# A load moved ahead in a queue, a rope sum moved to GpSimd, and a cast moved ahead of two normalisations, in a fused attention and feed-forward kernel

## Chip, cores and metric

One Trainium2 chip, 8 cores, one launch. Each core computes two blocks of 128 query rows and takes part in no exchange with the others. The metric is the device time in microseconds of the slowest core. The kernel before: 403.37 us, median of 3 runs (402.8 to 403.65).

## Reference, cut to what matters

```python
q, k, v = x @ Wq.T, x @ Wk.T, x @ Wv.T          # 32 query heads, 8 key/value heads of 128, 1024 tokens, E = 512
q = q * cos + rotate_half(q) * sin               # rope; k likewise
k, v = repeat(k, 4), repeat(v, 4)                # 4 query heads share one key head
scores = where(abs(i - j) < 128, -inf, q @ k.T / sqrt(128))
x = layernorm(x + (softmax(scores) @ v) @ Wo.T)
weights = sparsemax(x @ W_router.T + b_router)   # 8 experts of rank 16
x = layernorm(x + x @ W_base.T + b_base + ((x @ lora_A) * weights) @ lora_B)
```

All of it in fp32, and every large product is taken as three matmuls of split operands: high x high, high x low, low x high.

## The kernel before

**Tiling.** A core has 2 query blocks (I) and all 1024 tokens of its batch as keys. The work runs over 8 key groups (G), and each group has 2 steps, one for each query block: 16 steps (`STEPS`), numbered s. A step takes 4 heads: scores, masked row maximum, exp, normalisation, the turning of the probabilities, their product with v, and the product with Wo. Steps 1 to 12 (`MOVED_STEPS`) turn the probabilities in two parts: VectorE transposes 32x32 blocks (`turn_blocks`, L1453), and 16 DMAs from SyncE carry the blocks to their places (`move`, L408). Steps 0 and 13 to 15 turn them on TensorE.

**Splitting.** "High" is a cast, mostly on ScalarE (`split_high`, L1143, for weights; `qk_high`, `v_high`, `o_high`). "Low" is a subtraction, raw minus high: of weights on GpSimd (`split`, L464, two instructions), of the first k, q and v on VectorE (`qk_low`, L1403; `v_low`, L1417). Raw weights pass through two staging buffers in the order of `split_order`: load i waits until the split of load i-2 is done (`load`, L390). Loads 2 and 3 are the halves of the first q weights, load 10 is the second half of the first Wo, and load 12 belongs to step 1's work.

**Rope.** Unit r of q or k is one PSUM bank. `times_tables(r)` (L1372) makes one cosine product and two sine products on VectorE; the sine products all go to the one buffer `rope_s`. `rotated(r)` adds the two: on VectorE for units 0 to 5 (L1397), on GpSimd afterwards (L489). Then come `qk_high(r)` on ScalarE and `qk_low(r)`. The tables come in two halves of the tokens; unit 0 needs the first, unit 1 the second, unit 2 (the first of q) both.

**Order.** Every engine has its own program, an order written out by hand, and waits on counting semaphores. At the start VectorE runs L1551 to L1589: x and weight splits, `v_low(0)`, unit 0, `v_low(1)`, `qk_low(0)`, unit 1, unit 2 and so on. GpSimd builds an identity matrix and then splits loads 2 and 3 (L546, L547), then fills the masks. SyncE's queue is L422 to L455: all DMAs of the kernel are issued there, one after the other, and before step s it issues `move(s)` and then the loads up to two ahead. So `move(1)` stands behind load 12, and load 12 waits for the split of load 10. `move` itself waits for the four transposes of its step.

At the end of step 0 ScalarE runs exp(1, 3), the normalisations of heads 2 and 3 of step 1, `o_high(0)`, and then the cast of load 10 (L1240 to L1245).

Of the kernel before, what the change touches and what calls it, by code (L numbers as in the profile page):

```python
# [37 lines left out]
def attention_ffn(nc, xT, x, wq, wk, wv, wo, b_base, b_router, cosT, sinT, edges, inv_ranks, out):  # L38
# [80 lines left out]
    for s in range(STEPS):  # L119
        n, todo = s // 2, []  # L120
# [24 lines left out]
    with ctx:  # L145
# [242 lines left out]
        @block.sync  # L388
        def _(sp):
            def load(i):  # L390
                kind, n, half = split_order[i]
                src = {"wq": wq, "wk": wk, "wv": wv, "wo": wo}[kind]
                src = src[n, half] if kind in ("wq", "wo") else src[n]
                if i >= 2:

                    sp.wait_ge(*split_done(split_order[i - 2]))
                sp.dma_start(stage[i % 2][:, 0:src.shape[1]], src).then_inc(stage_in[i % 2], 16)

            def load_x(i):
                half, cut = X_PIECES[i][0], slice(*X_PIECES[i][1:])  # L400
                sp.dma_start(x_raw[:, half, cut], xT[half][:, cut]).then_inc(xt_in[i], 16)

            def load_tables(half):
                cut = slice(half * BANK, (half + 1) * BANK)
                sp.dma_start(cos_sb[:, cut], cosT[:, cut]).then_inc(tables_in[half], 16)
                sp.dma_start(sin_sb[:, cut], sinT[:, cut]).then_inc(tables_in[half], 16)

            def move(s):  # L408

                sp.wait_ge(blocks_turned, H * (moved_until(s) + 1))  # L410
                if moved_until(s):

                    sp.wait_ge(moved, 16 * BLOCKS * BLOCKS * moved_until(s))
                else:

                    sp.wait_ge(pT_ready, turned_until(s))
                for a, b in itertools.product(range(BLOCKS), repeat=2):
                    rows, to = slice(a * BLOCK, (a + 1) * BLOCK), slice(b * BLOCK, (b + 1) * BLOCK)
                    sp.dma_start(landing(s)[to, a], by_block(s)[rows, b]).then_inc(moved, 16)  # L419


            sp.dma_start(stage[0][:, 0:D], wk[0][:, 0:D]).then_inc(k_chunk_in, 16)  # L422
            load_x(0)
            sp.dma_start(stage[0][:, D:C * D], wk[0][:, D:C * D]).then_inc(stage_in[0], 16)
            for i in range(1, 4):
                load_x(i)
            sp.dma_start(stage[1][:, 0:C * D], wv[0][:, 0:C * D]).then_inc(v_chunks_in, 16)
            sp.dma_start(stage[1][:, C * D:], wv[0][:, C * D:]).then_inc(stage_in[1], 16)
            load_x(4)
            load_x(5)  # L430
            load_tables(0)
            load(2)
            load(3)
            load_tables(1)

            sp.dma_start(p_flat[:, 0:2 * I * P], edges).then_inc(edges_in, 16)
            sp.dma_start(y[:], x.rearrange("a p e -> p a e")).then_inc(y_in, 16)
            for i in range(4, len(start_splits)):
                load(i)
            sp.dma_start(inv_rank[:], inv_ranks.rearrange("(a n) -> a n", a=1).broadcast_to([P, NEXP])).then_inc(consts_in, 16)  # L440
            sp.dma_start(br[:], b_router.rearrange("(a n) -> a n", a=1).broadcast_to([P, NEXP]))\
                .then_inc(consts_in, 16)
            i = len(start_splits)
            loaded_until = len(start_splits)
            for s in range(STEPS):
                if has_moved(s):
                    move(s)
                if s == STEPS - 3:

                    sp.wait_ge(rope_sum, len(rope_order))  # L450
                    sp.dma_start(bb, b_base.rearrange("(a n) -> a n", a=1).broadcast_to([P, E])).then_inc(consts_in, 16)
                until = len(start_splits) + sum(len(todo) for todo in step_splits[:s + 1]) + AHEAD
                for i in range(loaded_until, min(until, len(split_order))):
                    load(i)
                loaded_until = until  # L455
            for i in range(I):
                for a, part in enumerate(PARTS[i]):
                    sp.wait_ge(*((ln2_done, i + 1), (ln2_last, 1))[a])
                    sp.dma_start(out[i][:, part], y[:, i, part]).then_inc(stored, 16)
            sp.wait_ge(stored, 16 * parts_until(I))  # L460

        @block.gpsimd
        def _(pool):
            def split(kind, n, half):  # L464

                hi, lo, _ = weight(kind, n, half)
                src = raw_weights((kind, n, half))
                if (kind, n, half) in high_on_act:
                    pool.wait_ge(w_high, high_on_act.index((kind, n, half)) + 1)
                else:  # L470
                    pool.wait_ge(proj_ready, rope_at[("q", n - 1, half)] + 1)
                    pool.wait_ge(base_summed, half + 1)
                    nc.gpsimd.tensor_scalar(hi, src, 1.0, 1.0, ALU.mult, ALU.mult).then_inc(w_hi_done, 1)
                    pool.wait_ge(w_hi_done, high_on_pool.index((kind, n, half)) + 1)
                a = lo.shape[1] // 2
                nc.gpsimd.tensor_tensor(lo[:, :a], src[:, :a], hi[:, :a].bitcast(F32), ALU.subtract)  # L476
                nc.gpsimd.tensor_tensor(lo[:, a:], src[:, a:], hi[:, a:].bitcast(F32), ALU.subtract)\
                    .then_inc(w_split, 1)
# [65 lines left out]
            pool.wait_ge(built, 7)  # L544
            nc.gpsimd.tensor_scalar(ident_r[:], ident[:], 1.0, 1.0, ALU.mult, ALU.mult).then_inc(built, 1)
            split(*split_order[2])  # L546
            split(*split_order[3])  # L547

            pool.wait_ge(edges_in, 16)
# [526 lines left out]
        def _(act):  # L1076
# [30 lines left out]
            def norm(s, h):  # L1107

                act.wait_ge(inverted, s * H + h + 1)
                nc.scalar.activation(row(s, h), row(s, h), ACT.Copy,  # L1110
                                     scale=row_inv[:, s % 2, h:h + 1]).then_inc(normed_last, 1)
# [109 lines left out]
            def first_step():  # L1221
                first, value = step_rope(0, 0), step_value(0)
                todo = split_order[7:8] + step_splits[0]
                p_high(0, 0)
                qk_high(5)
                p_high(0, 1)
                split_high(*todo.pop(0))
                exp(1, 0)
                exp(1, 1)
                p_high(0, 2)  # L1230
                p_high(0, 3)
                split_high(*todo.pop(0))
                exp(1, 2)
                p_high(0, 4)
                v_high(value)
                p_high(0, 5)
                qk_high(first)
                split_high(*todo.pop(0))
                p_high(0, 6)
                exp(1, 3)  # L1240
                norm(1, 2)
                norm(1, 3)
                o_high(0)
                for w in todo:
                    split_high(*w)  # L1245

            def even_step(s):
                value, last = step_value(s), s == MOVED_STEPS[-1]
# [108 lines left out]
        def _(dve):  # L1357
# [14 lines left out]
            def times_tables(r):  # L1372
                what, n, half = rope_order[r]
                upper, lower = slice(0, D // 2), slice(D // 2, D)
                dve.wait_ge(proj_ready, r + 1)
                if r >= 2:

                    dve.wait_ge(qk_split, r - 1)
                if r:

                    dve.wait_ge(rope_sum, r)
                if what == "k":
                    to_cos, to_sin, bank = rope_a[:, r % 2, :], rope_s[:], rope_bank(r)
                    cos, sin = (table[:, half * BANK:(half + 1) * BANK] for table in (cos_sb, sin_sb))
                else:
                    to_cos, to_sin, bank = (b.rearrange("p (h a t) -> p h a t", h=2, a=I)
                                            for b in (rope_a[:, r % 2, :], rope_s[:], rope_bank(r)))
                    cos, sin = (own(table[:]).unsqueeze(1).broadcast_to([P, 2, I, P]) for table in (cos_sb, sin_sb))
                nc.vector.tensor_tensor(to_cos, bank, cos, ALU.mult).then_inc(rope_cos, 1)
                nc.vector.tensor_tensor(to_sin[upper], bank[lower], sin[lower], ALU.mult)  # L1390
                nc.vector.tensor_tensor(to_sin[lower], bank[upper], sin[upper], ALU.mult).then_inc(rope_sin, 1)  # L1391

# [167 lines left out]
            x_low(5)  # L1560
            v_low(0)
            dve.wait_ge(tables_in[0], 32)
            rope(0)
            v_low(1)
            qk_low(0)
            dve.wait_ge(tables_in[1], 32)
            rope(1)
            rope(2)
            qk_low(1)
            qk_low(2)  # L1570
# [242 lines left out]
```

## Time and profile before

| of the profiled execution (slowest core, core 0) | |
|---|---|
| its own time | 404.26 us |
| span, first to last instruction | 402.5 us |
| spans of the eight cores | 398.0 to 402.5 us |
| TensorE busy | 382.0 us (95%) |
| VectorE busy | 316.6 us (79%) |
| ScalarE busy | 266.3 us (66%) |
| GpSimd busy | 275.5 us (68%) |
| chain that ended last, by engine | PE 43%, SyncE's queue 17%, DVE 10%, DMA 8%, ACT 8%, POOL 8%, issue 5% |

A busy share is an average over the span and tells nothing of order. The chain that ended last does: it is followed back from the last instruction, at each step to what released it. 17% of it lies in the issuing of DMAs on SyncE (line 419, the moves). In the rows, PE is TensorE, DVE VectorE, ACT ScalarE, POOL GpSimd, SPq the queue of SyncE; an idle time in brackets stands before the instruction, with what ended it.

### The profile page before, as it was taken

The page shows a single profiled execution, that of the slowest core. Times are in us where ns is not written, and L with a number is a line of the kernel's source. Part 1 is how long each engine was busy: PE and PEld are TensorE (multiplying, and loading weights), DVE is VectorE, ACT ScalarE, POOL GpSimd, SP SyncE. Part 2 cuts the span into 40 slices and gives each one's busy share as a digit, 9 for nine tenths or more (in the row PEclk, how much of TensorE's full clock was granted, in tenths as well). Part 3 has the DMA queues.
Part 4 walks back from the last instruction along what each step waited for, and adds up shares of the span by engine and source line. Part 5 has one row for each costly group of instructions (what it writes and reads, how often), then busy time and mean ns, then how long its engine had stood idle before and what let it go on. Part 6 is the DMA issues. An engine that isn't in the chain of part 4 may idle for free.

```text
span 402.5 us, 6129 instructions; the slowest of 8 cores (398.0 to 402.5 us)
## 1 busy us (share of the span) xinstructions
PE 382.0 (95%) x2111; PEld 327.0 (81%) x2111; DVE 316.6 (79%) x571; ACT 266.3 (66%) x424; POOL 275.5 (68%) x240
## 2 busy tenths in 40 slices
PE   8869999798999999999999999999999979999995
PEld 3868888587898889788988889889888778887895
DVE  2679897769898979797988979897988884875644
ACT  3443857655968778785968686777978494676321
POOL 2071737656887979876888978667978889377800
PEclk9989999899999999999999999999999989999999
DMA  7961122582737382836465564626364741030001
GB/s 146 295 204 60 57 62 70 148 217 70 208 100 194 101 210 74 214 90 161 128 156 159 154 187 109 163 86 157 143 151 139 199 115 57 22 101 5 2 0 54
DMA packets 19167, 49.96 MB, mean 124 GB/s; under 512 B 4416, under 2 KB 4928, under 8 KB 19136
## 3 DMA queue, kind: packets, MB, share of 16 engines
q1 hardware_dynamic: 19136, 49.57, 45.6%
q8 instruction: 17, 0.28, 0.3%
q14 instruction: 14, 0.11, 0.1%
HBM read 27.01 MB, written 0.52 MB: 68 GB/s over the span
## 4 chain that ended last, share of the span: by engine, by line
PE 43%; SPq 17%; DVE 10%; DMA 8%; ACT 8%; POOL 8%; issue 5%; ACTq 0%; DVEq 0%
SPq L419 17%; DMA p<-p 4%; PE ps_s L650 4%; PE ps_s L652 4%; PE ps_s L651 4%; DVE p L1455 3%; ACT pM_hi L1127 3%; POOL p_lo L515 3%; PE ps_r L650 3%; PE ps_r L652 3%; PE ps_r L651 3%; DMA stage<-in_wq 2%; PE ps_t L755 2%; PE ps_o L797 2%; PE ps_m L819 2%
## 5 line engine op out<-in xcount | busy, mean ns | idle before, releaser
L515 POOL TENSOR_TENSOR p_lo<-p,pM_hi 128x512 fp32r<-128x512 f32 x48 | 66.6, 1406 | 20.7 <-ACT pM_hi L1127 20.7
L1104 ACT ACTIVATE p<-p,neg_max 128x896 f32<-128x896 f32 x64 | 66.9, 1045 | 14.4 <-DVE neg_max L1440 13.1
L1437 DVE CUSTOM_DVE_ANT_0 p<-ps_s,mask 128x896 f32<-128x896 f32 x48 | 52.1, 1086 | 8.0 <-PE ps_s L652 7.6
L1127 ACT CAST pM_hi<-p 128x512 fp32r<-128x512 f32 x84 | 47.6, 614 | 14.4 <-DMA p<-p 14.3
L1110 ACT ACTIVATE p<-p,row_inv 128x896 f32<-128x896 f32 x52 | 52.6, 1037 | 1.1 <-DVE row_inv L1445 1.1
L1455 DVE STREAM_TRANSPOSE p<-p 128x896 f32<-128x896 f32 x48 | 51.8, 1093 | 1.6 <-ACT p L1110 1.5
L650 PE MATMUL ps_s<-k_hi,q_hi 128*128 128x448 f32 (+2 forms) x128 | 48.9, 382 | 1.6 <-POOL q_lo L504 1.2
L652 PE MATMUL ps_s<-k_hi,q_lo 128*128 128x448 f32 (+2 forms) x128 | 47.4, 370 | 0.0
L651 PE MATMUL ps_s<-k_lo,q_hi 128*128 128x448 f32 (+2 forms) x128 | 47.4, 370 | 0.0
L491 POOL TENSOR_TENSOR rope_a<-rope_a,rope_s 128x512 f32<-128x512 f32 x26 | 35.5, 1363 | 14.2 <-DVE rope_s L1391 14.1
L1459 DVE TENSOR_TENSOR p_lo<-p,pM_hi 128x512 fp32r<-128x512 f32 x36 | 43.3, 1204 | 1.8 <-ACT pM_hi L1127 1.8
L476 POOL TENSOR_TENSOR wq_lo<-stage,wq_hi 128x512 fp32r<-128x512 f32 x18 | 23.3, 1292 | 28.3 <-ACT wq_hi L1158 28.2
L650 PE MATMUL ps_r<-x_hi,wq_hi 128*128 128x256 f32 x112 | 32.6, 291 | 2.2 <-DVE rope_s L1391 2.2
L1131 ACT CAST oT_hi<-ps_o 128x512 fp32r<-128x512 f32 x15 | 8.8, 587 | 38.5 <-PE ps_o L797 36.4
L791 PE MATMUL ps_o<-pM_hi,v_hi 128*128 128x512 f32 x84 | 33.6, 400 | 0.2 <-ACT pM_hi L1127 0.2
L792 PE MATMUL ps_o<-pM_hi,v_lo 128*128 128x512 f32 x84 | 33.4, 398 | 0.0
L797 PE MATMUL ps_o<-p_lo,v_hi 128*128 128x512 f32 x84 | 30.6, 408 | 2.8 <-POOL p_lo L515 1.7
L652 PE MATMUL ps_r<-x_hi,wq_lo 128*128 128x256 f32 x112 | 32.4, 289 | 0.0
L651 PE MATMUL ps_r<-x_lo,wq_hi 128*128 128x256 f32 x112 | 32.4, 289 | 0.0
L650 PEld LDWEIGHTS ps_s<-k_hi,q_hi 128*128 128x128 f32 x128 | 24.3, 190 | 8.3 <-POOL q_lo L504 4.7
L504 POOL TENSOR_TENSOR q_lo<-rope_a,q_hi 128x512 fp32r<-128x512 f32 x14 | 19.4, 1386 | 10.6 <-ACT q_hi L1090 10.6
L651 PEld LDWEIGHTS ps_s<-k_lo,q_hi 128*128 128x128 f32 x128 | 24.3, 190 | 2.8
(300 smaller groups left out, 1141.2 us busy)
## 6 DMA issues: line engine op xcount, KB each, us to landing
p<-p SPq DMA_DIRECT2D x192, 112.0 KB, 2.3
stage<-in_wq SPq DMA_DIRECT2D x18, 512.0 KB, 3.9
stage<-in_wo SPq DMA_DIRECT2D x16, 512.0 KB, 3.6
stage<-in_wk SPq DMA_DIRECT2D x8, 256.0 KB, 3.0
stage<-in_wv SPq DMA_DIRECT2D x4, 512.0 KB, 3.6
p<-in_xT SPq DMA_DIRECT2D x4, 256.0 KB, 6.2
p<-in_xT SPq DMA_DIRECT2D x2, 512.0 KB, 9.1
stage<-in_wv SPq DMA_DIRECT2D x2, 256.0 KB, 7.7
```

The source lines that it names most:

```text
L419: sp.dma_start(landing(s)[to, a], by_block(s)[rows, b]).then_inc(moved, 16)
L515: nc.gpsimd.tensor_tensor(raw_tile(s, t, p_lo), raw_tile(s, t), high_tile(t).bitcast(F32), ALU.subtract).then_inc(pM_split, 1)
L650: nc.tensor.matmul(out_, a_hi, b_hi, start=first, stop=False)
L651: nc.tensor.matmul(out_, a_hi, b_lo, start=False, stop=False)
L652: return nc.tensor.matmul(out_, a_lo, b_hi, start=False, stop=last)
L797: mm = nc.tensor.matmul(out_bank(s), v_hi[values(s, t)], lo, start=False, stop=t == TV - 1)
L1104: nc.scalar.activation(row(s, h), row(s, h), ACT.Exp, bias=neg_max[:, s % 2, h:h + 1], scale=SCALE, accum_out=row_sum[:, s % 2, h:h + 1]). ...
L1110: nc.scalar.activation(row(s, h), row(s, h), ACT.Copy, scale=row_inv[:, s % 2, h:h + 1]).then_inc(normed_last, 1)
L1127: nc.scalar.copy(high_tile(t), raw_tile(s, t)).then_inc(pM_hi_done, 1)
L1437: nc.vector.tensor_tensor_reduce(row(s, h), *tiles, 1.0, MASKED, ALU.add, ALU.max, row_max[:, j, h:h + 1]).then_inc(masked, 1)
L1455: nc.vector.transpose(row(s, h), row(s, h)).then_inc(blocks_turned, 1)
L1459: nc.vector.tensor_tensor(raw_tile(s, t, p_lo), raw_tile(s, t), high_tile(t).bitcast(F32), ALU.subtract).then_inc(pM_split_last, 1)
```

## The change

The load of the first half of q's weights (load 2) is issued ahead of the first half of the rope tables. The sum of rope unit 0 goes from VectorE to GpSimd, between its splits of loads 2 and 3. In `times_tables` the wait for the sum before it stands behind the cosine product, in every use. At the start VectorE runs both of unit 1's table products ahead of `qk_low(0)`. At the end of step 0 ScalarE casts load 10 ahead of the two normalisations and of `o_high(0)`.

```diff
             load_x(5)
+            load(2)
             load_tables(0)
-            load(2)
             load(3)
             load_tables(1)
...
             split(*split_order[2])
+            rotated(0)
             split(*split_order[3])
...
                 exp(1, 3)
+                for w in todo:
+                    split_high(*w)
                 norm(1, 2)
                 norm(1, 3)
                 o_high(0)
-                for w in todo:
-                    split_high(*w)
...
-                if r:
-
-                    dve.wait_ge(rope_sum, r)
                 if what == "k":
...
                 nc.vector.tensor_tensor(to_cos, bank, cos, ALU.mult).then_inc(rope_cos, 1)
+                if r:
+
+                    dve.wait_ge(rope_sum, r)
                 nc.vector.tensor_tensor(to_sin[upper], bank[lower], sin[lower], ALU.mult)
...
             dve.wait_ge(tables_in[0], 32)
-            rope(0)
+            times_tables(0)
             v_low(1)
+            dve.wait_ge(tables_in[1], 32)
+            times_tables(1)
             qk_low(0)
-            dve.wait_ge(tables_in[1], 32)
-            rope(1)
+            rotated(1)
             rope(2)
```

## Rows read from the trace of the kernel before

**Rows 1.** The page's first line and the view of all cores.

```profile
span 402.5 us, 6129 instructions; the slowest of 8 cores (398.0 to 402.5 us)
...
core 4: 402.4 us, clock 0.995
```

**Rows 2.** Chain that ended last, core 0: start us, us, what.

```profile
75.88 0.33 SPq L397
```

**Rows 3.** Timeline of VectorE, core 0, start: start us, us, instruction, idle before.

```profile
24.55 1.72 DVE L1410 TENSOR_TENSOR k_lo<-rope_a,k_hi 128x512 fp32r<-128x512 f32 x1 [1.44 <-ACT k_hi L1085]
26.19 0.68 DVE L1389 TENSOR_TENSOR rope_a<-ps_o,cos_sb 128x512 f32<-128x512 f32 x1
...
28.40 0.69 DVE L1400 TENSOR_TENSOR rope_a<-rope_a,rope_s 128x512 f32<-128x512 f32 x1
29.22 0.69 DVE L1389 TENSOR_TENSOR rope_a<-ps_s,cos_sb 128x512 f32<-128x512 f32 x1
```

**Rows 4.** Timelines of ScalarE and GpSimd, core 0, start.

```profile
22.88 1.05 ACT L1158 CAST wq_hi<-stage 128x1024 fp32r<-128x1024 f32 x1 [0.50 <-DMA stage<-in_wq]
...
21.98 1.27 POOL L476 TENSOR_TENSOR wq_lo<-stage,wq_hi 128x512 fp32r<-128x512 f32 x1 [18.22 <-ACT wq_hi L1158]
```

**Rows 5.** The page's groups of instructions: busy us, mean ns, idle before.

```profile
L491 POOL TENSOR_TENSOR rope_a<-rope_a,rope_s 128x512 f32<-128x512 f32 x26 | 35.5, 1363 | 14.2 <-DVE rope_s L1391 14.1
```

**Rows 6.** TensorE, core 0: timeline; then a stretch's busy us by engine, clock.

```profile
24.53 0.39 PE L650 MATMUL ps_s<-x_hi,wq_hi 128*128 128x256 f32 x1 [3.12 <-POOL wq_lo L477]
...
26.00:29.00 3.00, 3.00 (x16) 3.00 (x15) 2.85 (x5) 0.00 (x0) 3.00 (x6) 0.50 0.44 98
```

**Rows 7.** SyncE's timeline, core 0; DMA issues with size, us to landing.

```profile
8.80 4.77 SPq L397 DMA_DIRECT2D stage<-in_wq  x2
14.93 0.73 SPq L406 DMA_DIRECT2D sin_sb<-in_sinT  x1
...
stage<-in_wq SPq DMA_DIRECT2D x1, 512.0 KB, 12.0
...
sin_sb<-in_sinT SPq DMA_DIRECT2D x1, 256.0 KB, 9.2
```

**Rows 8.** Timelines: core 0's move; then core 1 (two rows), core 4 (four).

```profile
76.33 10.13 SPq L419 DMA_DIRECT2D p<-p  x16
...
25.38 0.69 DVE L1389 TENSOR_TENSOR rope_a<-ps_s,cos_sb 128x512 f32<-128x512 f32 x1
72.66 9.89 SPq L419 DMA_DIRECT2D p<-p  x16
...
14.49 0.67 SPq L406 DMA_DIRECT2D sin_sb<-in_sinT  x1
27.43 0.69 DVE L1389 TENSOR_TENSOR rope_a<-ps_s,cos_sb 128x512 f32<-128x512 f32 x1
74.72 10.27 SPq L419 DMA_DIRECT2D p<-p  x16
88.48 2.19 ACT L1127 CAST pM_hi<-p 128x512 fp32r<-128x512 f32 x4 [5.42 <-DMA p<-p]
```

**Rows 9.** Timelines, core 0, end of step 0: ScalarE, VectorE, TensorE.

```profile
69.00 1.96 ACT L1110 ACTIVATE p<-p,row_inv 128x896 f32<-128x896 f32 x2
71.74 0.59 ACT L1131 CAST oT_hi<-ps_o 128x512 fp32r<-128x512 f32 x1 [0.78 <-PE ps_o L782]
...
72.50 1.11 DVE L1455 STREAM_TRANSPOSE p<-p 128x896 f32<-128x896 f32 x1
74.11 1.09 DVE L1455 STREAM_TRANSPOSE p<-p 128x896 f32<-128x896 f32 x1
...
76.00 0.47 PE L811 MATMUL ps_m<-wo_hi,oT_hi 128*128 128x512 f32 x1 [1.82 <-POOL wo_lo L477]
```

**Rows 10.** Timelines, core 0, step 1: ScalarE, TensorE.

```profile
88.15 2.18 ACT L1127 CAST pM_hi<-p 128x512 fp32r<-128x512 f32 x4 [4.13 <-DMA p<-p]
...
97.28 0.74 PE L797 MATMUL ps_o<-p_lo,v_hi 128*128 128x512 f32 x2 [1.03 <-DVE p_lo L1459]
```

## The prediction

> **What bounds the kernel now.** I read the page first: TensorE is busy for 95% of the span, yet the chain that ended last spends 17% in SyncE's issuing of moves. So TensorE is nearly full, but two stretches near the start are ordered by something else, and the change touches exactly these. Next the cores: they exchange nothing, and their spans run from 398.0 to 402.5 us [rows 1], so the metric is set by whichever core is latest; cores 0 and 4 are almost level.
>
> Then I compared cores at two points: the start of rope unit 2 on VectorE, and the first issue of move(1). Core 0 needs 76.33 - 29.22 = 47.11 us between them, core 1 72.66 - 25.38 = 47.28, core 4 74.72 - 27.43 = 47.29 [rows 3, 8]. The first point differs by 3.8 us from core to core and the interval by 0.2. So from unit 2 on nothing is anchored to an absolute time, and a microsecond won or lost before unit 2 arrives whole at move(1).
>
> What sets move(1)? Its last transpose ends at 74.11 + 1.09 = 75.20 [rows 9], but the first DMA goes out at 76.33 [rows 8]: in the chain, SyncE first issues load 12 at 75.88 [rows 2], which waited for GpSimd's split of Wo's second half. Behind it, ScalarE sits idle for 4.13 us until the moved blocks land at 88.15, and at the end of step 1 TensorE waits 1.03 us for a VectorE subtraction of that chain [rows 10]. So move(1)'s landing orders step 1, and what comes earlier there is passed on.
>
> **Part 1, the cast of Wo's second half.** It takes 1.05 us, by the cast of the same size [rows 4]. Today two normalisations (1.96 us from 69.00) and the cast of the output at 71.74 stand ahead of it [rows 9]. In the new order it runs from 69.00 to 70.05. GpSimd then has two subtractions of 1.27 us [rows 4]; it ends the first half's split at about 70.4, and so is done near 72.95, some 2.9 us earlier. Load 12 leaves then, and move(1) starts with the last transpose: 76.33 - 75.20 = 1.13 us earlier. That is the term I take.
>
> What is pushed back: the normalisations now end at 71.03 and 72.01, needed by the transposes at 72.50 and 74.11, so 1.5 and 2.1 us of cover remain; the output's cast starts at 72.01 instead of 71.74, and its subtraction stands between the two transposes, not before 73.5 [rows 9]. Cost nothing; without that cover each would cost up to its 1.05 us delay. TensorE's wait of 1.82 us at 76.00 for the same split [rows 9] goes as well; I count nothing for it, because TensorE then only waits for the move that much longer. The next to be late at move(1) is VectorE's transpose.
>
> On core 4 there is perhaps more. Its move ends issuing at 74.72 + 10.27 = 84.99 and lands at 88.48, 3.5 us later; on core 0 it is 88.15 - 86.46 = 1.7 us [rows 8, 10]. Load 12 goes out just ahead of the move in the same queue; sent 2.9 us ahead it is out of the way. Between no relief and the whole difference of 1.8 us I take half, 0.9.
>
> **Part 2, the load's order and the sum on GpSimd.** Only the order of load 2 (512 KB) and the first tables (512 KB) changes; load 3 still waits for v's split, and the second tables stand behind it as before. So the second sine table lands where it does, at 14.93 + 9.2 = 24.13 us on core 0, and the first tables take the place of load 2, 8.80 + 12.0 = 20.8 [rows 7]. GpSimd: load 2 comes some 2 us earlier, its split ends near 22.4. VectorE: unit 0's three products take 28.40 - 26.19 = 2.21 us [rows 3], from 20.8 to 23.0; the sum on GpSimd takes 1.36 us [rows 5] instead of 0.69 on VectorE [rows 3], to 24.4. The cast of load 3 is there at 22.88 + 1.05 = 23.93 [rows 4], so its split runs from 24.4 to about 26.9; the sum ahead of it costs it half a microsecond.
>
> Unit 1's products start at 24.13 instead of 26.19 and end at 26.34; the first of them covers the new wait for GpSimd's sum (behind that wait stand the two sine products and all of VectorE's queue, but 24.8 is later than 24.4). Then `qk_low(0)`, 0.69 us free-running, and unit 1's sum, 29.22 - 28.40 = 0.82 us to the next start [rows 3]: unit 2 would start at 27.85. Today's `qk_low(0)` took 1.72 us while GpSimd subtracted [rows 3]; in the new order it meets the end of load 3's split at 26.9, and unit 2 starts at 28.4. The gain at unit 2 lies between 29.22 - 28.4 = 0.8 and 1.4 us; I take 1.0.
>
> The trace shows 1.72 us against 0.69 for such an instruction beside a GpSimd subtraction [rows 3]. The Trainium skill, "SBUF — State Buffer", section "SBUF: two separate sides", says that a VectorE instruction with two SBUF inputs and a GpSimd instruction that reads SBUF exclude each other for the whole instruction. By it the sum on GpSimd is not free, and its split, held back by the sum, would block `qk_low(0)` for up to one whole subtraction, 1.27 us; unit 2 would then start at 29.1 and the gain be 0.1. The time of the subtraction that it meets speaks for the smaller loss.
>
> On core 4 the second sine table lands at 14.49 + 9.2 = 23.7 (with core 0's time to landing), and the same sum gives 23.7 + 2.21 + 0.69 + 0.82 = 27.4 against 27.43 [rows 7, 8]: nothing won. So this part helps the core with the late load and leaves others where they are.
>
> How wrong can it be? If the first tables land only with load 3, at 22.88 [rows 4], all of this slips by 2.1 us, unit 2 starts at 29.9 to 30.5, and core 0 loses up to 1.3. Ends: +1.4 and -1.3.
>
> TensorE's wait of 3.12 us at 24.53 for load 2's split, after which its granted clock was 0.50 of full (1.2 of 2.4 GHz) between 26 and 29 us [rows 6], shrinks to about 1 us, but it reappears ahead of the next projection, which waits for load 3's split at 26.9. A dip there costs what it costs today, half of 3 us; without one TensorE is early, and VectorE's order decides. I count nothing.
>
> In all later units the wait for a sum now stands behind the cosine product. In the trace the idle time before that product ends by TensorE alone, so I count nothing there either.
>
> **Sum.** Core 0: 402.5 - 1.13 - 1.0 = 400.4. Core 4: 402.4 - 1.13 - 0 - 0.9 = 400.4. The slowest core gains 2.0 to 2.1 us; as the landings vary between executions and the slowest of eight is what counts, I take 1.9. The profiled execution's own time is 404.26, 1.76 above its span and 0.89 above the median of the runs; 404.26 - 1.9 = 402.4, and by the median 403.37 - 1.9 = 401.5 us.
>
> **Rivals.**
> First, part 1 alone: on the core that ends last, unit 2 gains nothing or loses up to 0.9, as on core 4 without relief. 403.37 - 1.13 = 402.2 to 403.1, centre 402.7. For it: core 4's sum above. Against: core 0, as late, has 0.8 to 1.4 to win.
>
> Second, slower: the first tables come late and hold the sum, and the sum holds load 3's split behind it in GpSimd's queue, so that TensorE's next projection, VectorE's unit 3 and everything after wait. Split and sum end 3.9 us after the products (1.36 + 2.54). Today that projection can start at 29.2, so it loses from the point where the tables land after 29.2 - 3.9 - 2.21 = 23.1, and outweighs part 1 from 24.2; at 26 it is 403.37 - 1.13 + 2.9 = 405.1. Against: 512 KB ahead of them took load 2's landing no later than 20.8.
>
> Third, part 1 is not passed on: TensorE, not the move, limits step 1. Then only unit 2's gain is left, 403.37 - 0.5 = 402.9. Against: its waits in [rows 9, 10].
>
> Fourth, more: full relief of late moves and a start without collision, 1.13 + 1.4 + 0.9 = 3.4, 400.0 us. For it: core 4's landing. Against: it must hold on every slow core.
>
> The change does what it says: each moved instruction stands in an engine's written order.
>
> **How the numbers follow.** Forecast 0.52, first 0.2, second 0.06, third 0.1, fourth 0.12. A measurement of this kernel can tell about 0.2%, 0.8 us, from no change: faster is below 402.56, slower above 404.18. The forecast (400.6 to 402.4) and the fourth are faster, 0.64, with half of the first and a little of the third 0.74. The rest of these is no change, 0.20; the second is slower, 0.06. The range reaches from the fourth's centre to the upper end of the first: 399.9 to 403.3.
>
> **What would show it.** Right: move(1)'s first issue directly at the end of the fourth transpose, load 12 issued some 3 us before it; unit 2 about 1 us earlier on core 0, unchanged on core 4; about 47.2 - 1.1 = 46.1 us between them on every core. Wrong: first tables landing after 23 us; a VectorE idle time ended by GpSimd's sum; `qk_low(0)` above 1.5 us; or an interval from move(1) to the end that grew by what was won before it.

## The result

The changed kernel takes 402.35 us, median of 20 runs (400.54 to 413.04), the kernel before on the same chip 404.43 us (20 runs): ratio 0.9952, 95% interval 0.9936 to 0.9967, or 1.9 us less. In some runs some cores show a lower granted clock and take longer (0.92 to 0.93 on four cores of the run of 413.04 us); these are left out of every ratio and mean here. Measured again on a chip where the kernel before has a median of 405.28 us, the ratio was 0.9969 (0.9951 to 0.9987).

The profiled execution after took 402.85 us. Its page, the span and the chain that ended last:

```profile
span 401.1 us, 6128 instructions; the slowest of 8 cores (396.3 to 401.1 us)
PE 47%; SPq 15%; DVE 12%; DMA 8%; POOL 8%; issue 5%; ACT 5%; ACTq 0%; DVEq 0%
SPq L419 14%; PE ps_s L651 5%; PE ps_s L653 4%; PE ps_s L652 4%; DMA p<-p 4%; DVE p L1456 4%; POOL p_lo L515 3%; PE ps_r L651 3%; PE ps_r L653 3%; PE ps_r L652 3%; DMA sin_sb<-in_sinT 3%; ACT pM_hi L1128 2%; PE ps_t L756 2%; PE ps_m L812 2%; PE ps_m L813 2%
```

The queue of SyncE has 15% here and had 17% before, but this chain is core 4's and the one before was core 0's, so the difference is not the change alone. The landing of a sine table is now in the chain: the start waits for tables.

VectorE's timeline of core 0 after, at the start (start, us, operation, idle before):

```profile
19.93 0.69 DVE L1387 TENSOR_TENSOR rope_a<-ps_m,cos_sb 128x512 f32<-128x512 f32 x1 [1.60 <-DMA sin_sb<-in_sinT]
22.07 0.69 DVE L1422 TENSOR_TENSOR v_lo<-ps_s,v_hi 128x512 fp32r<-128x512 f32 x1
22.86 0.69 DVE L1387 TENSOR_TENSOR rope_a<-ps_o,cos_sb 128x512 f32<-128x512 f32 x1
25.01 1.43 DVE L1411 TENSOR_TENSOR k_lo<-rope_a,k_hi 128x512 fp32r<-128x512 f32 x1
26.36 0.77 DVE L1401 TENSOR_TENSOR rope_a<-rope_a,rope_s 128x512 f32<-128x512 f32 x1
27.05 0.68 DVE L1387 TENSOR_TENSOR rope_a<-ps_s,cos_sb 128x512 f32<-128x512 f32 x1
```

These answer to [rows 3]. Unit 1 starts at 22.86 instead of 26.19, unit 2 at 27.05 instead of 29.22. New is the wait of 1.60 us for the first tables ahead of unit 0. GpSimd and TensorE beside it:

```profile
22.12 1.30 POOL L491 TENSOR_TENSOR rope_a<-rope_a,rope_s 128x512 f32<-128x512 f32 x1 [1.54 <-DVE rope_s L1392]
23.37 1.30 POOL L476 TENSOR_TENSOR wq_lo<-stage,wq_hi 128x512 fp32r<-128x512 f32 x1
24.63 1.26 POOL L477 TENSOR_TENSOR wq_lo<-stage,wq_hi 128x512 fp32r<-128x512 f32 x1
25.94 0.39 PE L651 MATMUL ps_s<-x_hi,wq_hi 128*128 128x256 f32 x1 [1.45 <-POOL wq_lo L477]
```

The sum waits for its products, load 3's split stands behind the sum, and TensorE waits for that split. The wait of 3.12 us for load 2's split [rows 6] is gone on this core; the one that is left, for load 3's, is 1.45 us.

The end of step 0 on core 0 after: ScalarE's cast and two normalisations, GpSimd's last subtraction, VectorE's last transpose, SyncE's queue, and the first cast of moved blocks:

```profile
66.81 1.04 ACT L1159 CAST wo_hi<-stage 128x1024 fp32r<-128x1024 f32 x1
67.74 1.99 ACT L1111 ACTIVATE p<-p,row_inv 128x896 f32<-128x896 f32 x2
69.41 1.30 POOL L477 TENSOR_TENSOR wo_lo<-stage,wo_hi 128x512 fp32r<-128x512 f32 x1
71.92 1.09 DVE L1456 STREAM_TRANSPOSE p<-p 128x896 f32<-128x896 f32 x1
68.25 2.82 SPq L397 DMA_DIRECT2D stage<-in_wq  x2
73.04 10.16 SPq L419 DMA_DIRECT2D p<-p  x16
84.89 2.18 ACT L1128 CAST pM_hi<-p 128x512 fp32r<-128x512 f32 x4 [4.50 <-DMA p<-p]
```

GpSimd is done at 70.71, the queue has issued load 12 at 71.07, and move(1) begins at 73.04, with the end of the transpose at 73.01. Before, the queue had issued load 12 only at 75.88 + 0.33 = 76.21, and the move left at 76.33, behind a transpose that had ended at 75.20 [rows 2, 8, 9].

### The profile page after: what moved, and what is told of

It is laid out like the page before. It is cut to its first block, busy times and chain, and to the rows that moved or that the text cites. A ratio compares the mean times of both kernels' runs of the same rounds, so it can differ in the third digit from the quotient of the medians.

```text
span 401.1 us, 6128 instructions; the slowest of 8 cores (396.3 to 401.1 us)
## 1 busy us (share of the span) xinstructions
PE 381.6 (95%) x2111; PEld 324.7 (81%) x2111; DVE 315.7 (79%) x570; ACT 266.4 (66%) x424; POOL 276.5 (69%) x241
## 4 chain that ended last, share of the span: by engine, by line
PE 47%; SPq 15%; DVE 12%; DMA 8%; POOL 8%; issue 5%; ACT 5%; ACTq 0%; DVEq 0%
SPq L419 14%; PE ps_s L651 5%; PE ps_s L653 4%; PE ps_s L652 4%; DMA p<-p 4%; DVE p L1456 4%; POOL p_lo L515 3%; PE ps_r L651 3%; PE ps_r L653 3%; PE ps_r L652 3%; DMA sin_sb<-in_sinT 3%; ACT pM_hi L1128 2%; PE ps_t L756 2%; PE ps_m L812 2%; PE ps_m L813 2%
## 5 line engine op out<-in xcount | busy, mean ns | idle before, releaser
L491 POOL TENSOR_TENSOR rope_a<-rope_a,rope_s 128x512 f32<-128x512 f32 x27 | 36.7, 1360 | 15.4 <-DVE rope_s L1392 15.4
```

The source lines that it names most:

```text
L491: nc.gpsimd.tensor_tensor(rope_a[:, r % 2, :], rope_a[:, r % 2, :], rope_s[:], ALU.add)\
```

## The experiments

Each kernel's own time scatters by 1 us and more, because the slowest of eight cores counts. A finer measure is the span as the mean over eight cores and over the runs that count, against the kernel before in the same group of runs (400.03 us beside e1 to e4, 400.03 beside e5 to e8, 400.64 beside e9 to e12; one chip for each group); the error given is two standard errors. Beside it stand three stretches of each kernel's trace, which is one execution, as means over its eight cores: unit 0's first product to unit 2's, unit 2 to move(1)'s first issue, move(1) to the end. The kernel before has 8.45, 47.24 and 325.90.

| kernel | ratio, 95% interval | mean span against before | unit 0 to 2 | unit 2 to move(1) | move(1) to end |
|---|---|---|---|---|---|
| changed | 0.9952 (0.9936-0.9967) | not on record | 7.14 | 46.03 | 325.76 |
| e1_cast_only | 0.9978 (0.9962-0.9994) | -1.28 ± 0.27 | 8.53 | 46.05 | 325.91 |
| e2_start_only | 0.9988 (0.9966-1.001) | -0.43 ± 0.32 | 7.42 | 47.09 | 326.27 |
| e3_load_only | 0.9976 (0.9951-1.0) | -0.52 ± 0.40 | 7.92 | 47.10 | 325.94 |
| e4_no_load | 0.9992 (0.9966-1.0017) | -0.63 ± 0.42 | 9.20 | 46.00 | 325.27 |
| e5_sum_on_vector | 0.9951 (0.9929-0.9972) | -2.33 ± 0.35 | 7.12 | 45.98 | 325.33 |
| e6_load_and_cast | 0.9985 (0.9961-1.0009) | -1.63 ± 0.38 | 7.78 | 46.00 | 325.55 |
| e7_tensor_late | 0.9938 (0.9911-0.9965) | -2.33 ± 0.28 | 7.37 | 46.13 | 325.15 |
| e8_output_low_last | 0.9943 (0.992-0.9965) | -2.62 ± 0.33 | 7.19 | 45.47 | 325.79 |
| e9_changed_again | 0.9969 (0.9951-0.9987) | -1.65 ± 0.25 | 7.15 | 46.03 | 325.88 |
| e10_order_only | 0.997 (0.9949-0.9991) | -1.20 ± 0.25 | 8.47 | 45.96 | 325.77 |
| e11_vector_sum_low_last | 0.9932 (0.9909-0.9956) | -2.72 ± 0.42 | 7.24 | 45.39 | 325.74 |
| e12_transposes_first | 0.9921 (0.989-0.9953) | -2.71 (4 runs) | 7.13 | 44.16 | 327.33 |

**The cast alone, and the start alone.** The theory: two independent gains, each passed on whole.

```diff
 e1, against the kernel before
                 exp(1, 3)
+                for w in todo:
+                    split_high(*w)
                 norm(1, 2)
                 norm(1, 3)
                 o_high(0)
-                for w in todo:
-                    split_high(*w)
```

> The kernel before with part 1 alone: ScalarE's cast of Wo's second half ahead of the two normalisations and of the output's cast in step 0; startup as before. Theory (two independent gains, each passed on whole): from unit 2's first product to move(1)'s first issue 46.0 us on every core instead of 47.2; unit 2's start as before (mean over cores near 27.0, up to 4 us apart); the rest from move(1) to the end unchanged (mean 325.8); so about 1.2 us below the kernel before, ratio 0.997. Rival (part 1 is not passed on, TensorE limits step 1): interval 46.0, but 1.2 us more from move(1) to the end, ratio 1.000. Rival (the relief of the late core is what counts): core 4's span falls by 2 us or more, ratio 0.995, as with the whole change.

The interval is 46.05, the stretch behind it unchanged, the span 1.28 us shorter. The theory holds, and the rival that TensorE limits step 1 falls. The rival of the late core asked for a ratio of 0.995, which the interval excludes. Core 4's profiled span is 402.0 us, but its mean over the runs falls by 2.6 ± 1.1 us, core 0's by 2.0 ± 1.0 and core 5's by 0.0 ± 1.4; so whether some cores gain more than others is left open by these runs.

e2 is the changed kernel with that edit taken back.

> The changed kernel without the cast's move: load order, unit 0's sum on GpSimd and VectorE's new order alone. Theory: interval from unit 2 to move(1) stays at 47.2 us on every core, unit 2 starts at a mean of 26.3 us instead of 27.0 and the cores lie about 2 us apart instead of 4; 0.7 us below the kernel before by the mean, ratio 0.998, down to 0.996 if the latest core is what gains. Rival (the start is worth nothing, all is the cast): unit 2's mean at 27.0, ratio 1.000.

The interval is 47.09 on every core, unit 2 starts at a mean of 26.19, and the span gains 0.43 ± 0.32, barely clear of nothing. So the start is worth about a third of the cast, and the two sum to 1.7, between the two measurements of the whole (1.65 by e9 below, 1.9 by the first ratio).

**Which edit of the start?** Three are mixed there: load 2 ahead of the tables (load), VectorE's new order (order), the sum on GpSimd (sum).

```diff
 e3, against the kernel before
+            load(2)
             load_tables(0)
-            load(2)
             load(3)
```

> The kernel before with load 2 issued ahead of the first tables, nothing else; the sum of unit 0 stays on VectorE and its order is as before. Theory: TensorE's wait for load 2's split shrinks from 3 us to about 1, the tables land as late as load 2 did, and unit 2 starts 0 to 0.4 us earlier than before by the mean over cores (26.6 to 27.0), since q's and k's low half still stands ahead of unit 1; ratio 0.999 to 1.000. Rival (the load's order is the whole gain of the start): mean 26.3, ratio 0.998.

Unit 2's mean, 27.06, is no earlier than before (26.96), though the span gains 0.52 ± 0.40.

e4 is the changed kernel with that diff reversed: order and sum without the load.

> The changed kernel with the first tables ahead of load 2 again, as in the kernel before; the sum of unit 0 on GpSimd, VectorE's new order and the cast's move stay. Theory: GpSimd's sum now stands behind the split of a load 2 that lands about 2 us later; it ends near 25 us and holds unit 1's sine products or unit 2; unit 2's mean 27.0 to 27.4, no gain or 0.4 us lost against the kernel before; with the cast's 1.2 us a ratio of 0.997 to 0.998. Rival (the sum on GpSimd and the order on VectorE are the gain, not the load): mean 26.3 and a ratio of 0.995 as with the whole change.

Here the sum on GpSimd shows its price. GpSimd and VectorE of e4's core 0:

```profile
21.17 1.26 POOL L477 TENSOR_TENSOR wq_lo<-stage,wq_hi 128x512 fp32r<-128x512 f32 x1
22.39 1.29 POOL L491 TENSOR_TENSOR rope_a<-rope_a,rope_s 128x512 f32<-128x512 f32 x1
24.89 1.28 POOL L477 TENSOR_TENSOR wq_lo<-stage,wq_hi 128x512 fp32r<-128x512 f32 x1
21.77 0.69 DVE L1387 TENSOR_TENSOR rope_a<-ps_o,cos_sb 128x512 f32<-128x512 f32 x1 [0.32 <-DMA sin_sb<-in_sinT]
23.71 0.69 DVE L1391 TENSOR_TENSOR rope_s<-ps_o,sin_sb 64x512 f32<-64x512 f32 x1 [1.25 <-POOL rope_a L491]
25.13 1.59 DVE L1411 TENSOR_TENSOR k_lo<-rope_a,k_hi 128x512 fp32r<-128x512 f32 x1
```

The sum stands behind load 2's split, unit 1's sine product waits 1.25 us for it, and `qk_low(0)` takes 1.59 us beside load 3's split. Unit 0 to 2 is 9.20 us, the longest of all, unit 2's mean 27.57, and of the cast's 1.28 us only 0.63 are left. As the theory has it, but with 0.65 ± 0.44 us lost instead of 0.4 at most.

```diff
 e5, against the changed kernel
-            times_tables(0)
+            rope(0)
             v_low(1)
 ...
             split(*split_order[2])
-            rotated(0)
             split(*split_order[3])
```

> The changed kernel with the sum of unit 0 back on VectorE; load order, VectorE's other order and the cast's move stay. The fine measure here and below is the span, taken as the mean over the eight cores and the undisturbed runs: 400.03 us before, 398.06 changed, 398.75 with the cast's move alone. Theory (the gain of the start is the load's order, which lets GpSimd and TensorE begin earlier): VectorE pays 0.69 us for the sum, but GpSimd's split of load 3 ends 1.3 us earlier and no longer meets q's and k's low half (1.36 us down to about 0.9): 398.1 to 398.4. Rival (the sum on GpSimd is what gains): the whole 0.7 us is lost, 398.75.

It lands on neither number: 397.70 us, below both, so the rival falls plainly. GpSimd and VectorE of e5's core 0:

```profile
22.64 1.29 POOL L477 TENSOR_TENSOR wq_lo<-stage,wq_hi 128x512 fp32r<-128x512 f32 x1
20.84 0.69 DVE L1400 TENSOR_TENSOR rope_a<-rope_a,rope_s 128x512 f32<-128x512 f32 x1
24.18 0.82 DVE L1410 TENSOR_TENSOR k_lo<-rope_a,k_hi 128x512 fp32r<-128x512 f32 x1
24.92 0.77 DVE L1400 TENSOR_TENSOR rope_a<-rope_a,rope_s 128x512 f32<-128x512 f32 x1
```

Load 3's split now ends at 23.93 instead of 25.89, `qk_low(0)` meets none of it, and TensorE has no wait for it on this core. VectorE does one sum more and still reaches unit 2 in the same 7.12 us. What the sum on GpSimd saves is lost in two places. In the changed kernel's trace it is `qk_low(0)`, 1.36 us in the mean over the cores against 0.76 here, because the split is late. In the four other traces with the early load and the sum on GpSimd (e2, e7, e8, e9) `qk_low(0)` takes 0.96 to 1.05, but VectorE waits 0.4 to 0.8 us in the mean for the second sine table, as on core 3 of e9:

```profile
23.27 0.69 DVE L1387 TENSOR_TENSOR rope_a<-ps_o,cos_sb 128x512 f32<-128x512 f32 x1 [0.79 <-DMA sin_sb<-in_sinT]
```

e6 puts load and cast together on the kernel before (the diffs of e1 and e3).

> The kernel before with two of the four edits: load 2 ahead of the first tables, and the cast's move. Mean span as above. Theory (the load's order is the whole gain of the start, sum and order on VectorE add nothing): 400.03 - 1.28 (the cast alone, measured) - 0.5 (the load alone, measured with 0.2 of uncertainty) = 398.2, level with the changed kernel. Rival (the load alone gains nothing, as its profile with unit 2 at a mean of 27.06 us would have it; all three edits of the start are needed): 398.75, 0.7 us above the changed kernel.

398.40 us, nearer to the 398.2 than to the rival's 398.75, but with an error of 0.3 to 0.4 it decides between them poorly. Unit 2 starts at 26.88. The load alone is worth at most a few tenths, and the trace does not show them.

e10 is e5 with the load behind the tables again: order alone, with the cast.

> The kernel before with the cast's move and VectorE's new order (q's and k's low half behind unit 1's products), but with the tables ahead of load 2 and the sum of unit 0 on VectorE. It closes the set: with the cast's move the mean span was 398.75 us with no edit of the start, 398.4 with the load alone, 397.7 with load and order, 399.4 with order and GpSimd's sum. Theory (the load pays because GpSimd's two splits end before q's and k's low half begins; without it the instruction meets the split of load 3 and takes 1.3 us or more): unit 2 at a mean of 26.5 to 26.9, mean span 398.4 to 398.8. Rival (the order alone is the gain, by not letting unit 1 wait behind the low half): 397.7, level with load and order.

1.20 us under the kernel before, level with the cast's 1.28 (the expectation's 398.4 to 398.8 was -1.2 to -1.6): the order alone gains nothing, and the rival falls. In its trace unit 2 starts later than the 26.5 to 26.9 expected (27.50), and the collision that I named isn't the one: `qk_low(0)` takes 1.00 us in the mean. It is the sum of unit 0 that meets GpSimd's split of load 2, as it did on some cores before (1.01 us in the mean there, 1.30 here); on core 0:

```profile
20.31 1.29 POOL L477 TENSOR_TENSOR wq_lo<-stage,wq_hi 128x512 fp32r<-128x512 f32 x1
20.53 1.62 DVE L1400 TENSOR_TENSOR rope_a<-rope_a,rope_s 128x512 f32<-128x512 f32 x1
```

0.69 us of work ends 0.55 us behind GpSimd's subtraction. It took over 1.2 us on five of eight cores here, and 0.69 on all eight in e5. On four cores unit 1 also waits up to 1.41 us for its sine table.

So load and order work only together: the earlier load takes the split of load 2 away from the sum, the order takes `qk_low(0)` away from the split of load 3. The order also puts work into VectorE's waits for ScalarE's casts between units 0 and 2, which take 0.5 us in the mean before, 0.25 in e3 and nothing in e5. Together they cut unit 0 to 2 by 1.3 us; 0.6 of it is paid with later first tables, as unit 0 starts at a mean of 19.2 us over the ten kernels with the earlier load and at 18.6 over the four without.

**Is it the move that orders step 1?**

```diff
 e7, against the changed kernel
                 scores(s + 1, 1)
+                if s == MOVED_STEPS[0]:
+                    pe.wait_ge(qk_split, rope_at[("q", (s + 1) // I, 1)] + 1)
                 high_times_wo(s - 1)
```

> The changed kernel with TensorE's first product with Wo in step 1 made to wait for q's low half, which the scores behind it wait for anyway: TensorE does about 1.85 us of work after that point instead of before it, everything else as it is. It puts a price on TensorE at this place. Theory (the landing of move(1) orders step 1, TensorE has room there): mean span unchanged, 398.1, the wait ahead of the moved blocks' products shorter by what is lost. Rival (TensorE limits step 1, and the cast's move worked by giving it Wo earlier): 1.85 us more, 399.9.

The idle times of TensorE on core 0 between 70 and 100 us: one line in e7, three in the changed kernel.

```profile
74.41 0.53 PE L812 MATMUL ps_m<-wo_hi,oT_hi 128*128 128x512 f32 x1 [2.75 <-POOL q_lo L504]
```

```profile
74.62 0.47 PE L651 MATMUL ps_s<-k_hi,q_hi 128*128 128x448 f32 x1 [0.78 <-POOL q_lo L504]
90.54 0.51 PE L792 MATMUL ps_o<-pM_hi,v_hi 128*128 128x512 f32 x1 [1.28 <-ACT pM_hi L1128]
94.01 0.74 PE L798 MATMUL ps_o<-p_lo,v_hi 128*128 128x512 f32 x2 [1.10 <-DVE p_lo L1460]
```

TensorE loses 2.75 us at the new wait, and the two waits behind the moved blocks, 1.28 and 1.10, are gone. Nothing is lost in all: against the kernel before the mean span is 2.33 us less here and 1.65 in the changed kernel's own group (e9). TensorE had 2 us of room there (2.75 against 0.78 at the same point), and the move's landing orders the step. That TensorE limits step 1 is refuted up to that.

```diff
 e8, against the changed kernel
                 turn_blocks(1, 2)
-                o_low(0)
                 turn_blocks(1, 3)
+                o_low(0)
```

> The changed kernel with VectorE's subtraction of the output (0.65 us) behind step 0's last transpose instead of between the last two. Theory (move(1) starts at the end of that transpose, and what comes earlier there is passed on whole): interval from unit 2 to move(1) 45.4 us instead of 46.0, mean span 397.5, the best of all kernels so far. Rival (SyncE has another wait behind the transpose, or the output's later low half holds TensorE's products with Wo in step 1): the interval stays at 46.0 or the later stretch grows by as much, 398.1 or above.

The interval is 45.4 on six cores and 45.7 on two, the later stretch as before, the mean span 397.41: as expected. It has the lowest mean span of the single departures, though its 0.3 us against e5 and e7 are within the error.

e9 is the changed kernel again, beside the last three.

> The changed kernel once more, on the chip of the three runs that follow, so that they are compared with it without a difference between chips. By its runs so far 398.06 us of mean span (interval from unit 2 to move(1) 46.0, unit 2 at a mean of 26.3). If the runs of the last group stand 0.36 us lower for the chip alone, 397.7 here, and then the sum of unit 0 costs the same on either engine.

Neither number came: 398.99 us, but on a chip where the kernel before takes 0.6 us more, too. The difference is 1.65 ± 0.25 us, with 46.03 and 7.15 in the trace; across groups only such differences are compared. By these, the sum on GpSimd (e9 against e5) costs 0.7 ± 0.4; but e11 against e8 gives 0.1 ± 0.5, and e7, which has the sum on GpSimd, stands level with e5 on the same chip. In the traces unit 0 to 2 is 7.25 us in the mean of the five kernels with the early load and the sum on GpSimd, and 7.16 in the three with the sum on VectorE. With the load early its price lies between nothing and 0.7, and the traces speak for 0.1.

e11 takes e5 and e8 together.

> Two departures from the changed kernel together: the sum of unit 0 on VectorE, and the output's subtraction behind step 0's last transpose. Theory (gains ahead of move(1) add up and are passed on): unit 2 at a mean near 25.9, interval 45.4, mean span 0.6 us below the same kernel without the second departure, 397.1, and 0.6 to 1.0 below the changed kernel of this group. Rival (by now something else orders step 1, as the output's low half or TensorE): no lower than either departure alone, 397.4 to 397.7.

1.07 ± 0.45 us under the changed kernel of its group (397.92 against 398.99), interval 45.39. That the two gains add up is not shown: against the kernel before e11 is only 0.1 ± 0.5 us better than e8, and its trace stands where e8's does (7.24 and 45.39 against 7.19 and 45.47). The gain of e8 is there whole; that of e5 does not show beside it. By ratio, 0.9932 against 0.9969, e11 is below the changed kernel.

```diff
 e12, against e11
-                times_tables(step_rope(0, 1))
                 turn_blocks(1, 2)
                 turn_blocks(1, 3)
+                times_tables(step_rope(0, 1))
                 o_low(0)
```

> As the run before, and in step 0 VectorE does both last transposes ahead of the last rope unit's three products instead of behind them. ScalarE's normalisations end at 68.7 and 69.6 us on core 0 of the changed kernel, so the transposes run from 68.7 to 70.8 and move(1) starts some 2 us earlier; the rope unit ends 2.6 us later, and TensorE's scores of q's second half with it. Theory (the landing of move(1) orders step 1 and TensorE had room for 1.85 us at that place): interval 43.2 to 43.6, and 1 to 2 us less in all, 395.1 to 396.1 of mean span. Rival (the rope unit, 2.6 us late, becomes the bound, as the room shown so far is 1.85 only): the stretch from move(1) to the end grows by 2 us or more, mean span 397 to 398.

The interval falls by 1.23 us to 44.16 and the stretch behind it grows by 1.59; the mean span is that of e11 (397.93 against 397.92). The theory falls and the rival holds, with 1.59 us where it asked for 2. VectorE, SyncE's queue and TensorE's only idle time between 70 and 112 us on e12's core 0, and TensorE's on e11's core 0:

```profile
68.85 2.10 DVE L1455 STREAM_TRANSPOSE p<-p 128x896 f32<-128x896 f32 x2 [1.72 <-ACT p L1110]
68.27 2.83 SPq L397 DMA_DIRECT2D stage<-in_wq  x2
71.21 10.15 SPq L419 DMA_DIRECT2D p<-p  x16
76.37 0.48 PE L650 MATMUL ps_s<-k_hi,q_hi 128*128 128x448 f32 x1 [2.50 <-POOL q_lo L504]
```

```profile
73.70 0.47 PE L650 MATMUL ps_s<-k_hi,q_hi 128*128 128x448 f32 x1 [0.70 <-POOL q_lo L504]
89.17 0.50 PE L791 MATMUL ps_o<-pM_hi,v_hi 128*128 128x512 f32 x1 [0.85 <-ACT pM_hi L1127]
92.64 0.74 PE L797 MATMUL ps_o<-p_lo,v_hi 128*128 128x512 f32 x2 [1.12 <-DVE p_lo L1459]
...
```

TensorE waits 1.8 us longer for `q_lo`, and its waits behind the moved blocks are gone: the 2 us of room are used up, and blocks that land earlier find it busy. Beside this the transposes end at 70.95, but load 12 holds the queue until 71.10: the first limit of the move is nearly back.

## Why the prediction was right, point by point

**Part 1: right in size and cause.** Predicted 1.13 us between unit 2 and move(1); measured 1.21 in the trace and 1.28 ± 0.27 in the runs of e1. Load 12 was issued by 71.07, 2.0 us ahead of the move and not some 3: the 2.9 us of the prediction are against load 12's own old time. Moved by the 2.17 us that unit 2 was earlier on core 0, the predicted end of GpSimd's split, 72.95, is 70.78; it ended at 70.71. Move(1) starts with the last transpose, as said. "Passed on whole" held in every kernel but e12: 325.2 to 326.3 us from move(1) to the end, whatever came before.

**The relief of core 4, 0.9 us: wrong.** From the move's first issue to the first cast of its blocks core 4 took 13.76 us before, 13.26 after and 13.21 in e9; the mean over the cores went from 12.46 to 12.23, and to 12.29 in e2, where load 12 leaves as late as before. Every core shows 13 us or more in one kernel or another. The row of core 4 [rows 8] was scatter. In the mean of the traces the stretch is 12.49 us where load 12 leaves late (before, e2, e3) and 12.18 in the eleven where it leaves early, and traces of one kind differ among themselves by 0.4 to 0.8. This term was mis-sized: 0.2 to 0.3 instead of 0.9, and not shown to be tied to the cast.

**Part 2: the sum was near, the place was not.** I gave core 0 a gain of 1.0 and core 4 none. In the profile core 0 gained 2.17 (27.05 against 29.22) and core 4 0.74 (26.69 against 27.43), but e9's profile has unit 2 where it was before (mean 26.98): the landings move it by a microsecond from execution to execution. The runs of e2 say 0.43 for all cores together. Two details held in part. The second sine table orders unit 1: the chain up to 34 us on core 0 after has its landing right ahead of unit 1's product:

```profile
14.51 8.33 DMA sin_sb<-in_sinT
22.84 0.02 issue
22.86 0.69 DVE rope_a L1387
```

It took 8.33 us instead of the 9.2 of [rows 7]. But VectorE was busy until 22.76 (22.07 + 0.69), so here the table held it for 0.1 us; in e2, e7, e8 and e9 it held it for more. And TensorE's wait did reappear ahead of the projection that needs load 3's split, 1.45 us; on core 0 the granted clock stayed at 1.00 between 26 and 29 us, where it was 0.50 before [rows 6]:

```profile
26.00:29.00 3.00, 3.00 (x25) 1.00 0.51 175
```

On core 6 of the same execution it did fall behind a wait of 1.81 us, to 0.63 in that stretch. The dip, counted as nothing, has gone from one core and come to another, and no run prices it.

Two of the signs that the prediction names as wrong did come. `qk_low(0)` took over 1.5 us on cores 1, 3 and 4 (1.54, 1.58 and 1.55). And on core 4, the latest of that execution, GpSimd's sum stands in the chain ahead of unit 1's first sine product, though it held VectorE for 0.1 us only. Both belong to the sum on GpSimd.

**The sum on GpSimd: the step whose pricing failed.** I saw that the sum delays load 3's split and that `qk_low(0)` meets it, and still counted the edit as part of the gain. The runs show that the gain comes from load and order; the sum gives nothing at unit 2 with them (7.14 against 7.12 us) and costs 0.7 there without the load (9.20 against 8.47; 0.6 ± 0.5 in the runs). I took the collision of `qk_low(0)` as 0.55 us, the rest of the split; it cost 0.74 on core 0 (1.43 against 0.69) and 0.67 in the mean. How it is priced came out right: VectorE's instruction ends a fixed time behind the end of the subtraction in flight. On core 0 after, GpSimd's ends at 24.63 + 1.26 = 25.89 and `qk_low(0)` at 25.01 + 1.43 = 26.44, 0.55 us later. It is 0.55 in e4 (26.17 and 26.72), in e10 (21.60 and 22.15) and, on core 0 before, 0.54 (25.73 and 26.27, with [rows 3] and this row of GpSimd):

```profile
24.43 1.30 POOL L476 TENSOR_TENSOR wq_lo<-stage,wq_hi 128x512 fp32r<-128x512 f32 x1
```

So VectorE waits for the other's end and then runs. With this the rule that I weighed lightly, of the Trainium skill, "SBUF — State Buffer", section "SBUF: two separate sides", agrees.

**The total.** 1.9 us predicted; 1.9 and 1.3 measured by the two ratios, 1.65 by mean span on the second chip. The parts are 1.28 and 0.43, not 1.13 with 1.0 on one core and a relief of 0.9 on the other. So the mechanism was right for the larger part, and that the total was met is in part luck: a first term a little small stands beside two that were too large. The time itself, 401.5 us, was 0.85 below the measured 402.35, because the kernel before has a median of 404.43 in 20 runs and not the 403.37 of the first three. The range's upper end, 403.3, lies 0.2 above the 403.1 from which it is said to come. Of the rivals, the first (part 1 alone, 402.7) was nearest to the truth in its mechanism; the second did not come, as unit 0 had its tables by 20.2 on every core and not after 23.1; the third is refuted by e1 and, up to 2 us, by e7; the fourth needed the relief.

**Open.** Whether the load alone is worth the 0.4 us that the runs of e3 and e6 hint at, which unit 2 in their traces doesn't show; what the sum on GpSimd costs once the load is early, and whether the late cores gain more from the cast than the others.

## What to carry to other kernels

Take the interval between two marks on every core of a trace before pricing a change: where it is constant to 0.2 us and the marks are not, what is won before the first mark arrives at the second, and one execution's start is only scatter. A sum moved to GpSimd is not free because VectorE is spared 0.69 us: price what its queue then delays, whether a VectorE operation now meets a GpSimd operation in flight, and whether VectorE, once earlier, only waits for a table. Once a wait at the head of a queue is gone, look for the next at the same place (the transpose, 0.6 us in e8) and find how much room the other engines have (2 us on TensorE) before taking more.

## What was unexpected of the hardware

A VectorE subtraction or sum of 0.69 us that begins while GpSimd subtracts or adds ends 0.55 us after GpSimd does. In the first 32 us of the fourteen traces, over all cores, 238 begin so; 217 end 0.55 us after, the others 0.54 to 0.81, and the longest takes 1.80 (core 6 of e10). VectorE's rope products, which have one operand in PSUM, stay at 0.67 to 0.70 us beside the same instructions. The other way round GpSimd waits too: its subtraction at 21.05 on e5's core 0, begun 0.21 us behind VectorE's sum, takes 1.63 us instead of 1.3. The kernel before takes 0.6 us more of mean span on one chip than on another, half of what the cast is worth. And the first sine table lands 1.9 to 3.5 us apart on the cores of one execution, and unit 0 starts 1.5 to 3.4 us apart.
